# Issuing the scores of an attention unit across four row groups instead of two times two, in a two-attention, two-FFN kernel

### What is the reference?

```python
x = x + attn_a(layernorm(x)); x = x + ffn(layernorm(x))
x = x + attn_b(layernorm(x)); x = x + ffn(layernorm(x))

# attn_a: full (not causal), scores multiplied by a decay of the distance
scores = einsum('bhqd,bhkd->bhqk', qh, kh) * scale
scores = scores * exp(-0.0001 * |q - k|)
out = einsum('bhqk,bhkd->bhqd', softmax(scores), vh) @ Wo

# attn_b: rotated q and k, one key head and one value head for all 16 query heads, causal
scores = where(causal, -inf, einsum('bhqd,bkd->bhqk', rope(q), rope(k)) / sqrt(8))
out = einsum('bhqk,bkd->bhqd', softmax(scores), v) @ wo.T

# ffn, on xr and xk, mixes of x with the row before it
out = sigmoid(xr @ W_r.T) * (square(relu(xk @ W_k.T)) @ W_v.T)
```

### What does the change do?

The scores of both pairs of a unit are issued in one function. In A the left sides of all four heads come first, then the right sides of all four; the wait for the second chunk's slot stands ahead of the third left side (in the units without left sides, ahead of the third right side). In B the same is done with the four heads of the unit. In the third unit of B, the four matmuls that add the mask for a pair (two heads by two diagonal blocks of 128 columns) become two of 256 columns, and those of both pairs come after all scores. The matmul of the norms in B reads all 128 rows, not 64. The order of units, products and other steps is the same.

```diff
-            def scores(n, u, pair):
+            def scores(n, u):
+                c = 2 * (unit_base(n) + u)
+                def slot_free(chunk):
+                    if chunk > 2:
+                        pe.wait_ge(exp_done, chunk - 2)
+                    if chunk == 2:
+                        pe.wait_ge(v_placed, 1)
+                def score(j, col, k, q, k_quad, quad, variants, stop=True):
+                    rows = slice(32 * j, 32 * j + 32)
+                    at = S * (j % 2) + col
+                    return pe.matmul(slots[(c + j // 2) % 3][:, at:at + q.stop - q.start],
+                                     stacks[variants[0]][buf][rows, k_quad, k], stacks[variants[1]][buf][rows, quad, q],
+                                     start=col == 0 or kind == "A", stop=stop)
+                slot_free(c)
...
                 if kind == "A":
-                    if kt:
-                        for i, rows in groups:
-                            pe.matmul(slot[:, i * S:i * S + edge], stacks[KM][buf][rows, quad, keys],
-                                      stacks[QP][buf][rows, quad, 0:edge], start=True, stop=True)
-                    for i, rows in groups:
-                        last = pe.matmul(slot[:, i * S + edge:(i + 1) * S], stacks[KP][buf][rows, quad, keys],
-                                         stacks[QM][buf][rows, quad, edge:S], start=True, stop=True)
-                    last.then_inc(scores_done, 1)
+                    for j in range(GROUPS):
+                        if kt:
+                            if j == 2:
+                                slot_free(c + 1)
+                            score(j, 0, keys, slice(0, edge), quad, quad, (KM, QP))
+                    for j in range(GROUPS):
+                        if j == 2 and not kt:
+                            slot_free(c + 1)
+                        last = score(j, edge, keys, slice(edge, S), quad, quad, (KP, QM))
+                        if j % 2:
+                            last.then_inc(scores_done, 1)
                     return
...
+                for j in range(GROUPS):
+                    if j == 2:
+                        slot_free(c + 1)
+                    last = score(j, 0, keys, slice(kt * P, S), 0, quad, (KP, QM), kt < 2)
+                    if kt < 2 and j % 2:
+                        last.then_inc(scores_done, 1)
                 if kt == 2:
-                    for i, rows in groups:
-                        pe.matmul(slot[:, i * S + 256:i * S + 384], stacks[KP][buf][rows, 0, 3 * P:S],
-                                  stacks[QM][buf][rows, quad, 3 * P:S], start=False, stop=False)
-                    for i, rows in groups:
-                        pe.matmul(slot[:, i * S:i * S + P], mask[:, 0, :], mask[:, 1, :], start=False, stop=False)
-                        last = pe.matmul(slot[:, i * S + 256:i * S + 384], mask[:, 0, :], mask[:, 1, :],
+                    for j in range(GROUPS):
+                        score(j, 256, slice(3 * P, S), slice(3 * P, S), 0, quad, (KP, QM), False)
+                    for j in range(GROUPS):
+                        blocks = flat_ap(psum, 1024 * ((c + j // 2) % 3) + S * (j % 2), (2 * P, 2), (1, P))
+                        last = pe.matmul(blocks, mask[:, 0, :], bass.AP(mask, P, [[2 * P, P], [0, 2], [1, P]]),
                                          start=False, stop=True)
-                last.then_inc(scores_done, 1)
+                        if j % 2:
+                            last.then_inc(scores_done, 1)
...
-                    scores(n, u, 0)
-                    scores(n, u, 1)
+                    scores(n, u)
```

More of the change, by code:

```diff
@@ L242, in xb, with flat_ap @@
             return X[:, b, :, :].rearrange("p t d -> p (t d)")
+        def flat_ap(tensor, offset, *dims):
+            width = int(np.prod(tensor.shape[1:]))
+            return bass.AP(tensor, offset, [[width, P], *[list(d) for d in dims]])
         def copied(n, name):
@@ L810, in step @@
                 elif name == "norms":
-                    rows, of_k = (P, 0) if kind_of(n) == "A" else (64, 1)
+                    of_k = 0 if kind_of(n) == "A" else 1
                     pe.matmul(aux[0:32, :], norm_sum[:, 0, :], squares[:, 0, :], start=True, stop=True)
-                    last = pe.matmul(aux[32:64, :], norm_sum[0:rows, of_k, :], squares[0:rows, 1, :],
+                    last = pe.matmul(aux[32:64, :], norm_sum[:, of_k, :], squares[:, 1, :],
                                      start=True, stop=True)
@@ L828, in step @@
                     last.then_inc(aux_filled, 1)
-            def scores(n, u, pair):
+            def scores(n, u):
                 kind, buf = kind_of(n), n % 2
[L832 to L838, removed]
+                c = 2 * (unit_base(n) + u)
[11 more added lines that the diff above has]
+                slot_free(c)
+                if u == 0:
                     for v in (QM, KP):
                         pe.wait_ge(stacked[v][buf], stacked_target(v, n))
-                if kind == "A" and u == 1 and pair == 0:
+                if kind == "A" and u == 1:
                     for v in (QP, KM):
                         pe.wait_ge(stacked[v][buf], stacked_target(v, n))
-                groups = [(i, slice(32 * (2 * pair + i), 32 * (2 * pair + i) + 32)) for i in range(2)]
                 if kind == "A":
@@ L857, in scores @@
                     return
                 quad, kt = u // 3, u % 3
-                for i, rows in groups:
-                    last = pe.matmul(slot[:, i * S:i * S + S - kt * P], stacks[KP][buf][rows, 0, kt * P:(kt + 1) * P],
-                                     stacks[QM][buf][rows, quad, kt * P:S], start=True, stop=kt < 2)
-                if kt == 2:
-                    for i, rows in groups:
-                        pe.matmul(slot[:, i * S + 256:i * S + 384], stacks[KP][buf][rows, 0, 3 * P:S],
-                                  stacks[QM][buf][rows, quad, 3 * P:S], start=False, stop=False)
-                    for i, rows in groups:
-                        pe.matmul(slot[:, i * S:i * S + P], mask[:, 0, :], mask[:, 1, :], start=False, stop=False)
-                        last = pe.matmul(slot[:, i * S + 256:i * S + 384], mask[:, 0, :], mask[:, 1, :],
+                keys = slice(kt * P, (kt + 1) * P)
@@ L936, in _ @@
             general(pe, general_pe)
-        def flat_ap(tensor, offset, *dims):
-            width = int(np.prod(tensor.shape[1:]))
-            return bass.AP(tensor, offset, [[width, P], *[list(d) for d in dims]])
         def table_ap(name, *repeats):
```

### Where does the old version spend its time?

One profiled execution on the slowest core, in us unless ns is written; L12 is line 12 of the kernel. 1 busy time (PEld: TensorE's weight loads), 2 busy tenths in 40 slices (PEclk: granted clock), 3 DMA queues, 4 the chain that ended last, 5 costly groups with the idle time before them and its releaser, 6 DMA issues.

```text
span 562.3 us, 11727 instructions
## 1 busy us (share of the span) xinstructions
PE 514.0 (91%) x4599; PEld 205.5 (37%) x4599; DVE 388.2 (69%) x1021; ACT 425.0 (76%) x490; POOL 339.1 (60%) x357
## 2 busy tenths in 40 slices
PE   5699999999999999999998999999999999999873
PEld 3422323323233232332333343534444444444352
DVE  2547777777777777778777767676776758485763
ACT  2479888888988988888887777778686868687710
POOL 4654574776647766477473767768686767373311
PEclk9889999999999999999999999999999999999998
DMA  6732130220202203022001010101010100101000
GB/s 234 231 116 67 43 105 6 76 76 28 97 28 76 76 22 105 27 76 76 2 1 43 1 44 1 43 20 44 20 43 20 34 29 21 42 7 57 2 19 22
DMA packets 30681, 29.25 MB, mean 52 GB/s; under 512 B 3200, under 2 KB 29472, under 8 KB 30496
## 3 DMA queue, kind: packets, MB, share of 16 engines
q1 hardware_dynamic: 29520, 27.69, 15.0%
q10 hardware_dynamic: 1104, 0.79, 0.4%
HBM read 4.86 MB, written 2.10 MB: 12 GB/s over the span
## 4 chain that ended last, share of the span: by engine, by line
PE 61%; DVE 17%; ACT 14%; POOL 3%; issue 2%; SPq 1%; DMA 1%; DVEq 0%
PE o_bank L892 23%; ACT probs L734 13%; PE aux_bank L804 6%; PE scores L860 5%; DVE scores L962 5%; PE aux_bank L826 3%; PE aux_bank L818 3%; PE aux_bank L823 3%; PE scores L851 3%; PE aux_bank L808 3%; PE scores L854 3%; PE scores L867 2%; DVE mix_k L1080 2%; PE aux_bank L800 2%; POOL part_k L519 2%
## 5 line engine op out<-in xcount | busy, mean ns | idle before, releaser
L734 ACT ACTIVATE probs<-scores 128x1024 f32<-128x1024 f32 (+1 forms) x448 | 404.7, 968 | 102.0 <-DVE scores L962 94.9
L892 PE MATMUL o_bank<-probs,v_heads 128*32 128x512 f32 x1024 | 138.1, 611 | 2.5 <-DVE o_blocks L1045 1.8
L962 DVE TENSOR_TENSOR scores<-scores,pack_fold 128x256 f32<-128x256 f32 x256 | 104.1, 423 | 46.1 <-PE scores L854 43.0
L892 PE MATMUL o_bank<-probs,v_shared 128*32 128x512 f32 (+3 forms) x1024 | 88.6, 441 | 0.0
L854 PE MATMUL scores<-stack 32*128 32x256 f16 (+3 forms) x512 | 60.5, 298 | 6.4 <-ACT probs L734 5.7
L962 DVE TENSOR_TENSOR scores<-scores,pack_rest 128x256 f32<-128x256 f32 x128 | 50.0, 422 | 10.4 <-PE scores L860 9.3
L851 PE MATMUL scores<-stack 32*128 32x256 f16 (+2 forms) x384 | 43.2, 280 | 10.4 <-ACT probs L734 6.9
L617 POOL TENSOR_TENSOR residual<-gated,residual 128x512 f32<-128x512 f32 x15 | 19.1, 1276 | 54.5 <-DVE gated L1089 54.5
L580 POOL TENSOR_TENSOR parts<-folded,parts 128x512 f16<-128x512 f32 x38 | 44.5, 1172 | 9.7 <-ACT parts L742 6.7
L860 PE MATMUL scores<-stack 32*128 32x384 f16 (+2 forms) x384 | 47.4, 331 | 2.7 <-ACT probs L734 2.7
L512 POOL TENSOR_SCALAR pre_normed<-residual,pre_moments,pre_rstd 128x128 f32<-128x128 f32 x60 | 47.6, 804 | 2.6 <-POOL pre_rstd L598 2.5
(11 more groups left out here) (123 smaller groups left out, 781.1 us busy)
## 6 DMA issues: line engine op xcount, KB each, us to landing
stack<-parts SPq DMA_DIRECT2D x156, 128.0 KB, 2.1
out_dram<-residual SPq DMA_DIRECT2D x7, 256.0 KB, 2.3
pack_rest<-pack_rest_dram SPq DMA_DIRECT2D x1, 1742.0 KB, 9.0
pack_fold<-pack_fold_dram SPq DMA_DIRECT2D x1, 576.0 KB, 4.7
stack<-parts ACTq DMA_DIRECT2D x4, 128.0 KB, 2.4
stack<-stack SPq DMA_DIRECT2D x8, 64.0 KB, 1.9
pack_first<-pack_first_dram SPq DMA_DIRECT2D x1, 272.0 KB, 3.3
residual<-x_dram ACTq DMA_DIRECT2D x1, 256.0 KB, 4.1
```

The source lines that it names most:

```text
L734: act.activation(dst, src, ACT.Exp, scale=scale / (LIFT * LIFT)).then_inc(exp_done, 1)
L892: last = pe.matmul(o_bank[32 * j:32 * j + 32, q0:S], v, probs[:, g % 4, j, col:col + S - q0], start=first, stop=final and kt == 3)
L962: dve.tensor_tensor(blocks, blocks, table_ap(table, 2), op).then_inc(diag_done, 1)
```

### How long did it take before?

| quantity | value |
|---|---|
| median of three runs | 563.74 us (563.23 to 563.87) |
| profiled execution, its own time | 564.2 us |
| span of that execution | 562.3 us |
| TensorE matmuls busy | 514.0 us, 91% |
| ScalarE busy | 425.0 us, 76% |
| VectorE busy | 388.2 us, 69% |
| GpSimd busy | 339.1 us, 60% |
| chain that ended last | 61% TensorE, 17% VectorE, 14% ScalarE |

### What did the forecast say?

TensorE was taken to bound B, with TensorE and ScalarE both close to the limit in A. From 563.87 us before, 9 us won in B and 1 to 2 us net in A gave 553 us, range 545 to 562 us.

### What happened to the run time?

Change in run time: -0.3%.

| | before | after |
|---|---|---|
| median of 13 runs each | 563.87 us (562.75 to 564.95) | 562.34 us (560.35 to 563.86) |
| ratio after to before | | 0.997 (95% interval 0.9957 to 0.9982) |
| span of the profiled execution | 562.3 us | 561.3 us |
| TensorE matmuls busy | 514.0 us | 501.3 us |
| VectorE, ScalarE busy | 388.2, 425.0 us | 391.0, 429.2 us |

The kernel is 0.3% faster, where 553 us was forecast. TensorE's busy time falls by 12.7 us, and the span by 1 us.

What follows compares the result with a forecast made beforehand.

Steps and rivals of the forecast that it cites:

- The saving in B's third units: Third units of B: 0.79 us instead of 1.20, 0.41 us less in each of 32 units, 13 us.
- The step that kept some 70% of it: B: TensorE being the limit, some 70% of the 13 us counts, 9 us; the rest goes to waits for exponentials.
- its whole deduction, 4 us: B: the part of the 13 us not counted in the 9 us, lost to waits for exponentials that come closer.
- The step that counted 1 to 2 us won in A: A: up to 0.05 us in 96 units, 5 us; 1 to 2 us net after ScalarE's chain and the slot wait.
- the way in which the kernel could become slower: A: second slot's wait runs ScalarE dry, 0.2 us in each of 96 units, 19 us; about 573 us; slower: 0.14.

### Why was the forecast wrong?

The forecast was 553 us, from 9 us won in B and 1 to 2 us in A; the kernel takes 562.34 us against 563.87.

- The saving in B's third units, where matmuls add the causal mask, was right. The forecast put such a unit at 0.79 us where it took 1.20; it takes 0.82. That is 0.38 us in each of 32 units, 12 us of TensorE's time. The cause was right as well: the scores of all four heads side by side (0.28 us once instead of 0.27 twice), and one step from scores to masks instead of two (0.54 us of masks instead of 0.66). With the masks left unmerged the period of a B job was the same (28.37 against 28.35 us).
- The step that kept some 70% of it (9 of 13 us), because TensorE is the limit in B, was mis-sized: over the B jobs 5.6 us arrived, 46%. What ended the gain was a chain on VectorE that had been just hidden behind TensorE: copy of the values, two corrections, the transposed output, the copied rows, the scaled rows, the mix, and the read of the norms, 5.5 us from 440.36 to 445.84, before the first feed-forward matmul can start. In the old kernel this chain ended 0.27 us ahead of that matmul. The change lets TensorE come 0.38 us earlier there, and the chain itself grew: its scaled rows took 0.95 us instead of 0.55. In both kernels they end 1.32 us behind the start of the same GpSimd operation; this is read from the traces and was not tried by a run. With ScalarE emptying the norms' bank, the period fell by a further 0.59 us, to 27.76; in the old kernel the same move gave 0.03 us. Of the 0.78 us a job that were missing this explains 0.59. The rest, 0.2 us, was not tried; in the trace most of it stands in the scores right behind that matmul, which take 0.55 us against 0.39 before, with a wait for an exponential among them. The forecast had put its whole deduction, 4 us, down to such waits.
- The step that counted 1 to 2 us won in A had the wrong sign: A loses 2.8 us from the first job's gate to the seventh's, and with the change in A alone the kernel took 567.94 us against 564.08. The two pairs overlapped already, 0.33 us a unit before and after, so there was nothing to win. And the wait for the second chunk's slot now holds back the first chunk's right sides. The forecast named this wait as the way in which the kernel could become slower, with ScalarE running dry in each of 96 units, 19 us; that mechanism as described is not what happens. The wait is the cause: the old kernel with only that wait moved forward lost 0.56 us a job. But in the change the loss sits in one unit of the job. There the right sides came 0.66 us later than the left sides, VectorE's fold (the next job's keys times a table) stood behind the correction that waited for them, and GpSimd's rows for the feed-forward mix came 0.3 us later. In the old kernel with the wait alone moved, the fold came as late: 22.67 us behind the job's gate, against 22.65 after the change and 22.14 before. With the old order in this one unit the job took 35.52 us against 35.91 (35.50 before), and the kernel 558.44 us.
- The tail, the work behind the last job, which the forecast left out, had the clock at 0.67 in the profiled run after and at 1.00 before, a difference of 2.1 us in that pair of runs. Runs of both kernels come with either tail, so it blurs the comparison more than it explains it.

So the main cause: of 12 us of TensorE's time that were saved, only 5.6 arrived in B, because VectorE's chain ahead of the feed-forward layer took TensorE's place as the limit (with the change in B alone, taking the norms out of it brought 3.7 us over the B jobs, 225.77 to 222.07), and 2.8 us were given back in A by a wait that was moved forward. The change in B alone takes 558.20 us; with the norms also emptied by ScalarE, 553.84 us.

### What carries over to other kernels?

When the instructions of two buffers are interleaved on an engine that works in order, the wait for the second buffer becomes a wait for the first; look at what else stands behind the first buffer's result, on the next engine and the one after it. Before counting a saving on the engine that looks like the limit, look for the longest chain on the other engines between two of its fixed points: here it ended 0.27 us ahead of TensorE's work, and one link of it took 0.4 us longer once it started earlier, with its end at the same distance from an operation of a third engine. So of 1.5 us saved a job only 0.74 arrived. Moving a link of such a chain within its engine changed nothing for the better; giving it to an engine that was idle there did.

### What did the runs show of the hardware?

A first full-height mask matmul behind matmuls of 32-row groups took 0.16 us where the next ones took 0.06. Pairs of matmuls in different row groups overlapped even when they were issued pair by pair: a unit with left and right sides took 0.33 us in either order when nothing held it. The same VectorE operation differed by its surroundings: the mix of 128x512 took 1.41 us in a B job, while GpSimd was at work, and 0.73 us in the other mix of the same job, with GpSimd idle. The scaled rows (`part_k`, 128x512) took 0.48 us with GpSimd idle. Beside GpSimd's work, in seven B jobs of each of the fourteen traced kernels, they took 0.50 to 1.10 us and always ended 1.31 to 1.33 us behind the start of a GpSimd operation of 1.03 us; what couples the two engines was not tried. In the tail the granted clock fell from 2.4 to 1.2 GHz in some executions of either kernel and not in others, with the same instructions.
